# Attention softmax divided and stored per half, the values stage waiting for the half it needs

## The chip, the cores and the metric

The kernel runs on one core of one Trainium2 chip. The metric is the device time of one execution in microseconds (us); the median of the runs is compared.

## The reference

The reference is two graph networks behind one another. The first is two blocks of GATv2 attention over 50,000 nodes of 64 channels and 25,000 edges (sorted by destination) plus one self loop for each node. The second is a message-passing network on the same edges. What matters here is one attention block:

```python
xl = (x @ Wl).reshape(N, H, C)          # H = 4 heads, C = 64
xr = (x @ Wr).reshape(N, H, C)
f = leaky_relu(xl[src] + xr[dst] + (ea @ We).reshape(-1, H, C), 0.2)
logits = einsum('ehc,hc->eh', f, att)
a = exp(logits - segment_max(logits, dst)[dst])
alpha = a / segment_sum(a, dst)[dst]
out = segment_sum(xl[src] * alpha[:, :, None], dst).mean(axis=1) + bias
```

A graph norm and a ReLU stand ahead of each block, and a layer norm ahead of each network.

## The kernel before

The edges are padded to 25,600 and worked on as 50 chunks of 512 (`NCH` and `CH`). Each attention block goes through three stages, and each stage handles all chunks before the next begins.

- **Logits** (`gat_logits`): for each chunk the logits of the four heads go to the DRAM tensor `logits_row`.
- **Softmax** (`gat_softmax`): the logits are read back into tiles `sm_edge`, `sm_both`, `sm_carried` of 128 partitions x (2 halves, 4 heads, 100 edges), so that one partition holds 100 neighbouring edges of a half. VectorE (DVE) runs scans over the edges of a destination in both directions, ScalarE (ACT) takes two exponentials, TensorE (PE) transposes the ends of the rows. At the end VectorE takes the reciprocal of `sm_whole` (L1315) and multiplies `sm_edge` by it (L1316), both over all 800 elements of a partition. ACT then starts two stores to `alpha_row` in DRAM (L1270), one for each half of the edges, and waits for both.
- **Values** (`gat_values`): SyncE (SP) reads `alpha_row` chunk by chunk, each head broadcast over 64 partitions, into a ring of `RING` buffers. It issues four DMAs for `gv_alpha` (L1355), one for `gv_goes_on` (L1357), and one more: `gv_last` (L1359) in block 0, `gv_source_sums` (L1363) in block 1. For a chunk `c` the work is then: `part` on PE (L1370), `weigh` on DVE (L1428), `unite` on PE (L1387), `add_up` on DVE (a scan, L1445), `mix` on PE (L1398 in block 0, L1401 in block 1), the output tile `gv_out` (on ACT, L1502, in block 0; on DVE, `put_out`, L1452, in block 1), and four scatters of 128 rows each by GpSimd (POOL, `scatter_loop`, L1520). Block 0 also multiplies `edge_channels` by `gv_last` (`mark`, L1458). Block 1 also has `found` on PE (L1378) and `base` on DVE (L1435).

Each engine runs its own list of instructions in order; they meet through semaphores. PE's order in the values stage is written out by hand:

```python
part(0)
for c in range(NCH):
    part(c + 1)            # waits for weigh(c - 1)
    if not onward: found(c)    # onward: block 0
    unite(c)               # waits for weigh(c)
    if c: mix(c - 1)       # waits for add_up(c - 1)
```

DVE's order is `weigh(c + 1)`, `add_up(c)`, in block 1 `base(c)` and `put_out(c - 1)`, in block 0 `mark(c - 1)`. In block 1 `add_up(c)` waits for `found(c)` too, as it overwrites what `found` reads.

Between softmax and values all five engines pass a meeting (`meet`: drain, raise a shared semaphore, wait until all have raised it). Further meetings stand between logits and softmax, and after the values of block 0, where `gather_sources` and the second norm begin. The values of block 1 end the program section, with a barrier over all engines. The tiles of the softmax are released before those of the values stage are allocated. SP may refill a buffer of the ring when `weigh` and `mark` (block 0) or `weigh`, `add_up` and the store of `gv_source_sums` (block 1) of the chunk that held it are done.

Of the kernel before, what the change touches and what calls it, by code (L numbers as in the profile page):

```python
# [16 lines left out]
F32 = mybir.dt.float32  # L17
# [22 lines left out]
RG = 2  # L40
# [25 lines left out]
def build(nc, a, out):  # L66
    with ExitStack() as ctx:
# [61 lines left out]
        with gat, ExitStack() as edges:  # L129
# [10 lines left out]
            with programs(nc) as (block, held):  # L140
# [3 lines left out]
                all_met, = sems(held, nc, "softmax0", "met")  # L144
# [10 lines left out]
                gat_softmax(nc, block, held, m, 0)  # L155

                @block.gpsimd
                def _(pool):
                    pool.wait_ge(m["met"], 4)
                    early.close()  # L160

                meet(nc, all_met, "softmax0", block.sync, block.tensor, block.scalar, block.vector, block.gpsimd)
                gat_values(nc, block, held, m, 0, m["T"][1])
                meet(nc, held, "values0", block.sync, block.tensor, block.scalar, block.vector, block.gpsimd)
                m.update(weights[1])
                with ExitStack() as w:
                    gather_sources(nc, block, held, m, w)
# [7 lines left out]
                    gat_softmax(nc, block, held, m, 1)  # L175
                    meet(nc, held, "softmax1", block.sync, block.tensor, block.scalar, block.vector, block.gpsimd)
# [1045 lines left out]
def gat_softmax(nc, block, held, m, b):  # L1222
# [7 lines left out]
    with ExitStack() as ctx:  # L1230
        def rows(name):
            return ctx.enter_context(nc.sbuf_tensor(f"{stage}_{name}", [RT, RG, H, WR], F32))

        L, S, U, F, B, T, X = [rows(n) for n in ("edge", "self", "both", "forward", "backward", "whole", "carried")]
        SF = ctx.enter_context(nc.sbuf_tensor(f"{stage}_tiles_forward", [H, ROWS + 1], F32))
        SB = ctx.enter_context(nc.sbuf_tensor(f"{stage}_tiles_backward", [H, ROWS + 1], F32))
        loaded, ends, carries, shifted, powers, done, written, taken, dv = sems(
            held, nc, stage, "loaded", "ends", "carries", "shifted", "powers", "done", "written", "taken", "dve_chain")
        banks, ident = m["bank"], m["ident"]
        flat = lambda t: t[:, :, :, :].rearrange("t g h p -> t (g h p)")  # L1240

        @block.tensor
        def _(pe):
            for n in range(2):

                pe.wait_ge(ends, 2 * n + 1)
                for g in range(RG):
                    nc.tensor.transpose(banks[4][0:H, g * RT:(g + 1) * RT], F[:, g, :, WR - 1], ident[0:RT, 0:RT])
                    last = nc.tensor.transpose(banks[5][0:H, g * RT:(g + 1) * RT], B[:, g, :, 0], ident[0:RT, 0:RT])
                last.then_inc(carries, 1)  # L1250

                pe.wait_ge(ends, 2 * n + 2)
                for g in range(RG):
                    nc.tensor.transpose(banks[6][0:RT, g * H:(g + 1) * H], SF[:, g * RT:(g + 1) * RT], ident[0:H, 0:H])
                    last = nc.tensor.transpose(banks[7][0:RT, g * H:(g + 1) * H], SB[:, g * RT + 1:(g + 1) * RT + 1], ident[0:H, 0:H])
                last.then_inc(carries, 1)

        @block.scalar
        def _(act):
            for n, to in enumerate((L, U, X)):  # L1260
                for g in range(RG):
                    act.dma_start(to[:, g, :, :], m["logits_row"][n, :, g * RT * WR:(g + 1) * RT * WR]
                                  .rearrange("h (t p) -> t h p", p=WR)).then_inc(loaded, 16)
            act.wait_ge(shifted, 1)
            nc.scalar.activation(flat(S), flat(T), ACT.Exp, scale=-1.0).then_inc(powers, 1)
            act.wait_ge(shifted, 2)
            nc.scalar.activation(flat(L), flat(L), ACT.Exp).then_inc(powers, 1)
            act.wait_ge(done, 1)
            for g in range(RG):
                act.dma_start(m["alpha_row"][:, g * RT * WR:(g + 1) * RT * WR].rearrange("h (t p) -> t h p", p=WR), L[:, g, :, :]  # L1270
                              ).then_inc(written, 16)
            act.wait_ge(written, 16 * RG)

        @block.vector
        def _(dve):
            step = in_order(dve, dv)
            passes = [0]

            def over_destination(n, x, forward, backward, tiles_forward, tiles_backward, inside, op0, op1, mask0, mask1):

                step(nc.vector.tensor_tensor_scan(flat(F), flat(forward), flat(x), 0.0, op0, op1))
                nc.vector.tensor_tensor_scan(flat(B)[:, ::-1], flat(backward)[:, ::-1], flat(x)[:, ::-1],
                                             0.0, op0, op1).then_inc(ends, 1)
                dve.wait_ge(ends, 2 * n + 1)
                step(nc.vector.tensor_tensor(flat(T), flat(F), flat(B), op1))
                if inside:

                    step(nc.vector.tensor_tensor(flat(T), flat(T), flat(x), ALU.subtract))
                dve.wait_ge(carries, 2 * n + 1)
                step(nc.vector.tensor_tensor_scan(SF[:, 1:ROWS + 1], tiles_forward[:, :], banks[4][0:H, 0:ROWS], 0.0, op0, op1))  # L1290
                nc.vector.tensor_tensor_scan(SB[:, 0:ROWS][:, ::-1], tiles_backward[:, :][:, ::-1],
                                             banks[5][0:H, 0:ROWS][:, ::-1], 0.0, op0, op1).then_inc(ends, 1)
                dve.wait_ge(carries, 2 * n + 2)
                for bank, mask in ((banks[6], mask0), (banks[7], mask1)):
                    for r in range(ROWS // RT * H):
                        at, h = divmod(r, H)
                        last = nc.vector.scalar_tensor_tensor(T[:, at, h, :], mask[:, at, :], bank[0:RT, r:r + 1], T[:, at, h, :],
                                                              op0, op1)
                        last.then_inc(taken, 1)
                    passes[0] += RG * H  # L1300
                    dve.wait_ge(taken, passes[0])

            step(nc.vector.memset(SF[:, 0:1], 0.0))
            step(nc.vector.memset(SB[:, ROWS:ROWS + 1], 0.0))
            dve.wait_ge(loaded, 16 * RG * PARTS)
            step(nc.vector.tensor_tensor(flat(L), flat(L), flat(U), ALU.add))
            step(nc.vector.tensor_tensor(flat(L), flat(L), flat(X), ALU.add))
            step(nc.vector.tensor_scalar(flat(U), flat(L), 0.0, None, ALU.max))
            over_destination(0, U, m["nF"], m["nB"], m["nWF"], m["nWB"], False, ALU.add, ALU.max, m["nInF"], m["nInB"])
# [9 lines left out]
def gat_values(nc, block, held, m, b, table):  # L1319
# [4 lines left out]
    with ExitStack() as ctx:  # L1324
# [41 lines left out]
        def _(pe):  # L1366
# [835 lines left out]
```

## Time and profile before

| | |
|---|---|
| median of 3 runs | 2322.02 us (2318.8 to 2326.11) |
| time of the profiled execution | 2320.97 us |
| span of the profiled execution | 2318.9 us |
| PE busy / DVE busy / POOL busy / ACT busy | 70% / 64% / 63% / 37% of the span |
| mean granted clock of TensorE | 0.845 of full speed |

The time of the profiled execution lies 2.1 us above its span, which runs from the first to the last instruction recorded. The shares of busy time are means over stages with different limits, so a change at one place is to be read from the stage in which it stands.

### The profile page before, as it was taken

The numbers are of one execution on the slowest core, as the hardware profiler recorded it, in microseconds if no ns is written. First come the engines' busy times: TensorE is split into PE (matmuls) and PEld (weight loads), VectorE is DVE, ScalarE is ACT, GpSimd is POOL, SyncE is SP. The second block draws the span as 40 slices with busy tenths as digits, with TensorE's granted clock in tenths as the row PEclk, the third lists the DMA queues.
The fourth block names the chain that finished last, engine by engine and source line by source line (L and its number), as shares of the span: only waits on it lengthen the run. The fifth ranks groups of instructions, "written<-read, shape, count | busy, mean of one in ns | idle before, by whom it ended". The sixth has DMA issues, their size and how long they took to land. (4 is left out here: it accounts for less than half of the span.)

```text
span 2318.9 us, 26632 instructions
## 1 busy us (share of the span) xinstructions
PE 1613.7 (70%) x7359; PEld 908.0 (39%) x7359; DVE 1491.4 (64%) x2412; ACT 848.4 (37%) x1466; POOL 1457.1 (63%) x1436
## 2 busy tenths in 40 slices
PE   6618869887299991887854989806777576664345
PEld 6516733332144440222212444404444275653345
DVE  6765578885677673555646655516877576662587
ACT  5403357885000001888850000004545443341025
POOL 7767777772077776777711777757777478777101
PEclk9859989999599995899986999958888877775668
DMA  7826633433255541233322755436666354421667
GB/s 259 275 48 209 230 119 115 118 119 96 63 181 172 153 137 36 79 99 91 98 73 89 223 184 182 138 111 227 236 211 231 98 200 180 176 98 46 287 277 325
DMA packets 199879, 364.64 MB, mean 157 GB/s; under 512 B 60354, under 2 KB 116682, under 8 KB 199614
## 3 DMA queue, kind: packets, MB, share of 16 engines
q1 hardware_dynamic: 130990, 274.49, 34.3%
q0 software_dynamic: 46704, 52.62, 8.7%
q10 hardware_dynamic: 22048, 35.93, 4.6%
q8 instruction: 58, 0.95, 0.2%
q14 instruction: 79, 0.65, 0.1%
HBM read 242.86 MB, written 125.80 MB: 159 GB/s over the span
## 5 line engine op out<-in xcount | busy, mean ns | idle before, releaser
L1520 POOL DMA_INDIRECT table_x<-gv_out,sidx x200 | 194.8, 974 | 163.9 <-ACT gv_out L1502 106.3
L1520 POOL DMA_INDIRECT table_dy<-gv_out,sidx x200 | 194.8, 974 | 158.6 <-DVE gv_out L1452 98.9
L1520 POOL DMA_INDIRECT table_mean<-en_out,sidx x200 | 230.6, 1153 | 94.6 <-issue 59.5
L1774 POOL DMA_INDIRECT en_changes<-table_dy,gidx x200 | 226.3, 1131 | 76.4 <-issue 60.2
L893 POOL DMA_INDIRECT gs_rows<-table_x,gidx x200 | 203.6, 1018 | 72.9 <-issue 60.2
L412 POOL DMA_INDIRECT edge_channels<-in_x,gidx x200 | 205.0, 1025 | 67.5 <-issue 60.2
L412 POOL DMA_INDIRECT edge_channels<-table_x,gidx x200 | 192.1, 960 | 69.2 <-issue 60.7
L1387 PE MATMUL bank<-gv_weighted,wout 128*64 128x512 f32 x400 | 205.7, 639 | 25.8 <-DVE gv_weighted L1428 25.7
L1696 ACT ACTIVATE en_node_hidden<-bank,AB 128x384 f32<-128x384 f32 x66 | 43.9, 665 | 444.2 <-PE bank L1666 442.4
L1022 PE MATMUL bank<-gl_difference,wedge 80*128 80x512 f32 x400 | 200.5, 624 | 0.0
L1014 PE MATMUL bank<-gl_destination,wself 64*128 64x512 f32 x200 | 115.7, 660 | 81.9 <-DVE gl_self L1157 75.8
L1157 DVE SCALAR_TENSOR_TENSOR gl_self<-bank,gl_self 128x512 f32<-128x512 f32 x200 | 134.2, 689 | 47.5 <-PE bank L1022 43.7
L1080 ACT ACTIVATE gl_self<-bank,eem 128x512 f32<-128x512 f32 x200 | 126.6, 684 | 81.4 <-PE bank L1031 78.5
L1428 DVE TENSOR_TENSOR gv_weighted<-bank,gv_alpha 128x1024 f32<-128x1024 f32 x100 | 121.2, 1212 | 30.6 <-DMA gv_last<-last_row 13.9
L1370 PE MATMUL bank<-edge_channels,wdiff 128*128 128x512 f32 x200 | 113.7, 654 | 31.1 <-ACTq L208 31.1
L1445 DVE TENSOR_TENSOR_SCAN edge_channels<-gv_goes_on,edge_channels,bank 64x512 f32<-64x512 bf16 x98 | 124.1, 1267 | 16.5 <-PE bank L1387 16.3
L1150 DVE TENSOR_TENSOR gl_difference<-edge_channels,gl_destination 64x512 f32<-64x512 f32 x100 | 68.2, 682 | 101.5 <-ACT gl_destination L1073 53.3
L1653 PE MATMUL bank<-wmean,en_node_hidden 128*128 128x128 f32 x390 | 97.0, 337 | 46.6 <-DVE en_node_sum L1737 45.8
L1022 PEld LDWEIGHTS bank<-gl_difference,wedge 80*128 80x128 f32 x400 | 68.5, 191 | 136.8 <-issue 133.5
L1014 PE MATMUL bank<-edge_channels,wself 64*128 64x512 f32 x200 | 118.7, 675 | 0.0
L1502 ACT ACTIVATE gv_out<-bank 128x256 f32<-128x256 f32 x50 | 19.2, 384 | 270.7 <-DMA table_x<-gv_out,sidx 208.9
L1031 PE MATMUL bank<-gl_self,att 128*32 128x512 f32 x400 | 109.3, 626 | 3.4 <-DVE gl_self L1157 3.4
(289 smaller groups left out, 3852.2 us busy)
## 6 DMA issues: line engine op xcount, KB each, us to landing
gv_alpha<-alpha_row SPq DMA_DIRECT2D x400, 128.0 KB
h_channels<-in_xT SPq DMA_DIRECT2D x13, 960.0 KB, 7.8
table_x<-h_centred SPq DMA_DIRECT2D x13, 960.0 KB, 4.8
gb_rows<-table_x ACTq DMA_DIRECT2D x13, 960.0 KB, 6.3
table_x<-gb_next ACTq DMA_DIRECT2D x13, 960.0 KB, 8.3
en_node_sum<-in_x SPq DMA_DIRECT2D x13, 960.0 KB
en_node_change<-table_dy SPq DMA_DIRECT2D x13, 960.0 KB
en_node_first<-table_x SPq DMA_DIRECT2D x13, 960.0 KB
```

The source lines that it names most:

```text
L412: pool.indirect_dma_start(m["HT"][:, at:at + C], None, table[:, :], bass.IndirectOffsetOnAxis(ap=m["gidx"][:, t, side:side + 1], axis=0)). ...
L893: pool.indirect_dma_start(m["G"][i % AHEAD][:, j, :], None, m["T"][1][:, :], bass.IndirectOffsetOnAxis(ap=m["gidx"][:, t, 0:1], axis=0)).t ...
L1014: nc.tensor.matmul(z_bank[i % 2][f][:, :], m["wself"][f * C:(f + 1) * C, f * P:(f + 1) * P], of, start=True, stop=False, skip_group_check= ...
L1022: nc.tensor.matmul(z_bank[i % 2][f][:, :], m["wedge"][:, f * P:(f + 1) * P], DA[i % RING][:, :], start=False, stop=True, skip_group_check= ...
L1080: nc.scalar.activation(RS[i % 2][:, f, :], z_bank[i % 2][f][:, :], ACT.Relu, bias=m["eem"][:, f:f + 1]).then_inc(rs, 1)
L1157: nc.vector.scalar_tensor_tensor(RS[i % 2][:, f, :], z_bank[i % 2][f][:, :], 0.0, RS[i % 2][:, f, :], ALU.max, ALU.subtract).then_inc(apar ...
L1370: nc.tensor.matmul(diff_bank[c % 2][:, :], m["wdiff"][:, :], HT[:, c * CH:(c + 1) * CH], start=True, stop=True).then_inc(apart, 1)
L1387: last = nc.tensor.matmul(unit_bank[c % 2][0:C, :], m["wout"][:, f, :], V[c % 2][:, f, :], start=f == 0, stop=f == 1)
L1428: nc.vector.tensor_tensor(V[c % 2][:, :, :], diff_bank[c % 2][:, :].unsqueeze(1).to_broadcast([P, 2, CH]), AL[c % RING][:, :, :], ALU.mult ...
L1445: nc.vector.tensor_tensor_scan(HT[0:C, first:first + CH], CB[c % RING][0:C, :], unit_bank[c % 2][0:C, :], HT[0:C, first - 1:first] if c el ...
L1520: pool.indirect_dma_start(table[:, :], bass.IndirectOffsetOnAxis(ap=m["sidx"][:, t:t + 1], axis=0), OE[k][:, j, :], None, bounds_check=N - ...
L1774: pool.indirect_dma_start(G[p % RING][:, j, :], None, m["DY"][:, :], bass.IndirectOffsetOnAxis(ap=m["gidx"][:, t, 0:1], axis=0)).then_inc( ...
```

## The change

Softmax: the reciprocal and the multiplication run once for each half (400 elements of a partition) in place of once for both. ACT starts the store of a half as soon as that half is multiplied. Each half has a semaphore of its own (`written0`, `written1`).

Values: the meeting between softmax and values is gone. SP waits for the first half ahead of chunk 0 and for the second half ahead of chunk 25 (12,800 edges are 25 chunks). In block 0 the four other engines wait for a semaphore `freed`, which POOL raises once it has released the tiles of earlier stages. In block 1 no wait stands in the meeting's place, and the tiles of `gather_sources` are released ahead of the softmax. The softmax's tiles stay allocated through the values stage. The values ring has five buffers in place of six. On PE `unite(c)` now comes ahead of `found(c)`.

```diff
-                gat_softmax(nc, block, held, m, 0)
-
-                @block.gpsimd
-                def _(pool):
-                    pool.wait_ge(m["met"], 4)
-                    early.close()
-
-                meet(nc, all_met, "softmax0", block.sync, block.tensor, block.scalar, block.vector, block.gpsimd)
-                gat_values(nc, block, held, m, 0, m["T"][1])
+                with ExitStack() as w:
+                    gat_softmax(nc, block, held, m, 0, w)
+
+                    @block.gpsimd
+                    def _(pool):
+                        pool.wait_ge(m["met"], 4)
+                        early.close()
+                        pool.sem_inc(freed, 1)
+
+                    for engine in (block.sync, block.tensor, block.scalar, block.vector):
+
+                        @engine
+                        def _(eng):
+                            eng.wait_ge(freed, 1)
+
+                    gat_values(nc, block, held, m, 0, m["T"][1])
...
-                    gather_sources(nc, block, held, m, w)
+                    rows = w.enter_context(ExitStack())
+                    gather_sources(nc, block, held, m, rows)
...
-                    gat_softmax(nc, block, held, m, 1)
-                    meet(nc, held, "softmax1", block.sync, block.tensor, block.scalar, block.vector, block.gpsimd)
+                    rows.close()
+                    gat_softmax(nc, block, held, m, 1, w)
                     gat_values(nc, block, held, m, 1, m["DY"])
...
-            act.wait_ge(done, 1)
             for g in range(RG):
+                act.wait_ge(done, g + 1)
                 act.dma_start(m["alpha_row"][:, g * RT * WR:(g + 1) * RT * WR].rearrange("h (t p) -> t h p", p=WR), L[:, g, :, :]
-                              ).then_inc(written, 16)
-            act.wait_ge(written, 16 * RG)
+                              ).then_inc(written[g], 16)
+            for g in range(RG):
+                act.wait_ge(written[g], 16)
...
-            step(nc.vector.reciprocal(flat(T), flat(T)))
-            nc.vector.tensor_tensor(flat(L), flat(L), flat(T), ALU.mult).then_inc(done, 1)
+            for g in range(RG):
+                whole, edge = [t[:, g, :, :].rearrange("t h p -> t (h p)") for t in (T, L)]
+                step(nc.vector.reciprocal(whole, whole))
+                nc.vector.tensor_tensor(edge, edge, whole, ALU.mult).then_inc(done, 1)
...
-    RING = 6
+    RING = 5
...
                 if c >= RING:
                     sp.wait_ge(weighted, c - RING + 1)
                     sp.wait_ge(marked if onward else summed, c - RING + 1)
+                for g in range(RG):
+                    if c == g * RT * WR // CH:
+                        sp.wait_ge(m["written"][g], 16)
                 for h in range(H):
...
+                unite(c)
                 if not onward:
                     found(c)
-                unite(c)
                 if c:
                     mix(c - 1)
```

## Rows read from the trace of the kernel before

**Rows 1.** Groups by line, POOL: busy, mean ns | idle before, releasers.
```profile
L1520 POOL DMA_INDIRECT table_x<-gv_out,sidx x200 | 194.8, 974 | 163.9 <-ACT gv_out L1502 106.3 <-issue 57.6
L1520 POOL DMA_INDIRECT table_dy<-gv_out,sidx x200 | 194.8, 974 | 158.6 <-DVE gv_out L1452 98.9 <-issue 59.7
```

**Rows 2.** Timeline, POOL, first scatter of each values stage: start, us [idle before].
```profile
638.54 1.02 POOL L1520 DMA_INDIRECT table_x<-gv_out,sidx  x1 [101.43 <-ACT gv_out L1502]
...
1267.78 1.00 POOL L1520 DMA_INDIRECT table_dy<-gv_out,sidx  x1 [95.53 <-DVE gv_out L1452]
```

**Rows 3.** Timeline, all engines, block 0: softmax's end and values' first chunks.
```profile
610.22 5.15 DVE L1315 RECIPROCAL sm_whole<-sm_whole 128x800 f32<-128x800 f32 x1
615.40 0.99 DVE L1316 TENSOR_TENSOR sm_edge<-sm_edge,sm_whole 128x800 f32<-128x800 f32 x1
616.42 0.93 ACTq L1270 DMA_DIRECT2D alpha_row<-sm_edge  x2
620.65 2.38 SPq L1355 DMA_DIRECT2D gv_alpha<-alpha_row  x4
620.73 3.69 PE L1370 MATMUL bank<-edge_channels,wdiff 128*128 128x512 f32 x4 [15.62 <-ACTq L208]
...
627.21 1.23 DVE L1428 TENSOR_TENSOR gv_weighted<-bank,gv_alpha 128x1024 f32<-128x1024 f32 x1 [10.82 <-DMA gv_last<-last_row]
...
628.49 3.67 PE L1387 MATMUL bank<-gv_weighted,wout 128*64 128x512 f32 x4 [4.08 <-DVE gv_weighted L1428]
...
632.10 2.08 PE L1370 MATMUL bank<-edge_channels,wdiff 128*128 128x512 f32 x2
...
636.11 1.10 PE L1398 MATMUL bank<-wrow,edge_channels 128*128 128x64 f32 x8
```

**Rows 4.** Timeline, all engines, block 1: the same stretch.
```profile
1247.08 0.93 ACTq L1270 DMA_DIRECT2D alpha_row<-sm_edge  x2
1251.18 2.37 SPq L1355 DMA_DIRECT2D gv_alpha<-alpha_row  x4
...
1251.27 3.78 PE L1370 MATMUL bank<-edge_channels,wdiff 128*128 128x512 f32 x4 [15.51 <-ACTq L208]
...
1254.98 1.41 PE L1378 MATMUL bank<-wmean,edge_channels 64*128 64x64 f32 x8
...
1257.74 1.93 PE L1387 MATMUL bank<-gv_weighted,wout 128*64 128x512 f32 x4 [1.35 <-DVE gv_weighted L1428]
...
1260.66 1.10 PE L1378 MATMUL bank<-wmean,edge_channels 64*128 64x64 f32 x8
...
1265.04 1.26 DVE L1445 TENSOR_TENSOR_SCAN edge_channels<-gv_goes_on,edge_channels,bank 64x512 f32<-64x512 bf16 x1
...
1266.54 0.40 DVE L1452 TENSOR_TENSOR gv_out<-bank,biasb 128x256 f32<-128x256 f32 x1
```

**Rows 5.** Groups by line and shape, DVE: two shorter instructions of the split kinds.
```profile
L1170 DVE TENSOR_TENSOR gl_centred<-edge_channels,gl_rows 128x256 f32<-128x256 f32 x50 | 21.4, 428 | 1.7
...
L1760 DVE RECIPROCAL en_node_rows<-en_node_rows 128x30 f32<-128x30 f32 x13 | 4.3, 332 | 4.2 <-ACT en_node_rows L1721 4.2
```

**Rows 6.** The tile alpha_row: time from issue to landing of its stores.
```profile
DMA to landing us min/median/max: 2.9/3.1/3.3
```

**Rows 7.** Windows: length, busy us of PE, PEld, DVE, ACT, POOL, granted clock, DMA share, GB/s.
```profile
606.00:620.70 14.70, 0.00 (x0) 0.00 (x0) 10.26 (x16) 0.00 (x0) 0.00 (x0) 0.50 0.10 28
624.00:624.50 0.50, 0.42 (x1) 0.00 (x0) 0.00 (x0) 0.00 (x0) 0.00 (x0) 0.80 0.58 209
634.00:634.50 0.50, 0.50 (x2) 0.29 (x2) 0.00 (x0) 0.00 (x0) 0.00 (x0) 0.56 0.77 252
1255.50:1256.00 0.50, 0.50 (x5) 0.50 (x5) 0.00 (x0) 0.00 (x0) 0.00 (x0) 0.83 0.69 221
```

**Rows 8.** Timeline, DVE, block 0, running stage: mark of chunk 7, weigh of chunk 12.
```profile
670.85 0.69 DVE L1458 TENSOR_TENSOR edge_channels<-bank,gv_last 128x512 f32<-128x512 f32 x1 [0.68 <-PE bank L1407]
...
681.39 1.21 DVE L1428 TENSOR_TENSOR gv_weighted<-bank,gv_alpha 128x1024 f32<-128x1024 f32 x1
```

More of the change, by code:

```diff
@@ L143, in build @@
                 early = ExitStack()
-                all_met, = sems(held, nc, "softmax0", "met")
+                freed, = sems(held, nc, "early", "freed")
                 gn0 = norm_begin(nc, block, early, m, "gn0", a["gn_weight"][0:1, :], a["gn_bias"][0:1, :], a["gn_mean_scale"][0:1, :])
@@ L1219, in _, with gat_softmax @@
                 set_apart(i)
-def gat_softmax(nc, block, held, m, b):
+def gat_softmax(nc, block, held, m, b, ctx):
     stage = f"sm{b}"
[L1230 to L1267, printed above, removed]
-            act.wait_ge(done, 1)
-            for g in range(RG):
-                act.dma_start(m["alpha_row"][:, g * RT * WR:(g + 1) * RT * WR].rearrange("h (t p) -> t h p", p=WR), L[:, g, :, :]
-                              ).then_inc(written, 16)
-            act.wait_ge(written, 16 * RG)
[L1274 to L1309, printed above, removed]
-            dve.sem_inc(shifted, 1)
-            nc.vector.tensor_tensor(flat(L), flat(L), flat(T), ALU.subtract).then_inc(shifted, 1)
-            dve.wait_ge(powers, 2)
-            over_destination(1, L, m["cF"], m["cB"], m["wF"], m["wB"], True, ALU.mult, ALU.add, m["inF"], m["inB"])
-            step(nc.vector.tensor_tensor(flat(T), flat(T), flat(S), ALU.add))
-            step(nc.vector.reciprocal(flat(T), flat(T)))
-            nc.vector.tensor_tensor(flat(L), flat(L), flat(T), ALU.mult).then_inc(done, 1)
@@ new lines, in rows @@
+    def rows(name):
+        return ctx.enter_context(nc.sbuf_tensor(f"{stage}_{name}", [RT, RG, H, WR], F32))
+    L, S, U, F, B, T, X = [rows(n) for n in ("edge", "self", "both", "forward", "backward", "whole", "carried")]
+    SF = ctx.enter_context(nc.sbuf_tensor(f"{stage}_tiles_forward", [H, ROWS + 1], F32))
+    SB = ctx.enter_context(nc.sbuf_tensor(f"{stage}_tiles_backward", [H, ROWS + 1], F32))
+    loaded, ends, carries, shifted, powers, done, taken, dv = sems(
+        held, nc, stage, "loaded", "ends", "carries", "shifted", "powers", "done", "taken", "dve_chain")
@@ new lines, in gat_softmax, with _ @@
+    m["written"] = written = pair(held, nc, stage, "written")
+    banks, ident = m["bank"], m["ident"]
+    flat = lambda t: t[:, :, :, :].rearrange("t g h p -> t (g h p)")
+    @block.tensor
+    def _(pe):
+        for n in range(2):
+            pe.wait_ge(ends, 2 * n + 1)
+            for g in range(RG):
+                nc.tensor.transpose(banks[4][0:H, g * RT:(g + 1) * RT], F[:, g, :, WR - 1], ident[0:RT, 0:RT])
+                last = nc.tensor.transpose(banks[5][0:H, g * RT:(g + 1) * RT], B[:, g, :, 0], ident[0:RT, 0:RT])
+            last.then_inc(carries, 1)
+            pe.wait_ge(ends, 2 * n + 2)
+            for g in range(RG):
+                nc.tensor.transpose(banks[6][0:RT, g * H:(g + 1) * H], SF[:, g * RT:(g + 1) * RT], ident[0:H, 0:H])
+                last = nc.tensor.transpose(banks[7][0:RT, g * H:(g + 1) * H], SB[:, g * RT + 1:(g + 1) * RT + 1], ident[0:H, 0:H])
+            last.then_inc(carries, 1)
```

50 lines of the change are left out of this document (added).

## The prediction, made before the changed kernel ran

> **What bounds the kernel now.** I read the groups by line first. POOL's scatters are the thing to see there [rows 1]: in each values stage 200 of them take 194.8 us, and POOL's idle time before them is 163.9 and 158.6 us. The timeline of POOL [rows 2] puts 101.43 and 95.53 us of that ahead of the very first scatter. What remains is 62.5 and 63.1 us, of which 57.6 and 59.7 are "issue", 0.29 us between one scatter and the next. So from its first scatter to its last POOL hardly waits for anybody (under 5 us in 200 scatters): the stage lasts from the first scatter about 194.8 + 62.5 = 257 us, 5.15 us per chunk, and its end moves with its first scatter and with nothing else. Behind block 0's values stands a meeting of all engines, behind block 1's a barrier, so an earlier end is passed on to all that follows.
>
> The gain per block is therefore one number: by how much the first scatter comes earlier. The timeline of the start [rows 3, 4] gives the chain to it: reciprocal, multiplication, store of alpha, meeting, SP's loads of chunk 0, `weigh(0)`, then PE's `unite(0)`, `part(2)`, `unite(1)`, `mix(0)`, the output tile, the scatter. The last view is the granted clock of TensorE in windows [rows 7], because PE has just idled when this chain reaches it.
>
> **The split.** The reciprocal takes 5.15 us on 800 elements [rows 3] and 0.33 on 30 [rows 5], that is 6.26 ns for each further element, so 400 take about 2.65. The multiplication takes 0.99 us on 800 and 0.43 on 256: 400 take about 0.58. With 0.03 between them the first half is ready 3.26 us after 610.22, at 613.48 in place of 616.39: 2.91 earlier. Exact halves, the other bound, would give 3.07. I take 2.91, as short instructions have a fixed part. The second half is ready at about 616.75, 0.36 later than everything was before. That is hidden: DVE's next instruction, `weigh(0)`, waits for loads until past 623. Without that cover it would cost 0.36 per block.
>
> **The store and the meeting.** From the first store's issue to SP's first load 4.23 us passed in block 0 and 4.10 in block 1 [rows 3, 4]. In it lie the issue of the second store, its landing, and the meeting. Now SP needs one store's landing, 3.1 us (2.9 to 3.3) [rows 6], and some 0.05 to go on. That takes off 1.08 and 0.95. SP's first load comes 2.91 + 1.08 = 3.99 us earlier in block 0 (at 616.66) and 3.86 in block 1 (at 1247.32); bounds 3.7 to 4.3 from the landings and the exact halves.
>
> What waits behind the new wait on SP: all loads of the ring, `gv_goes_on` and the like too, in the same order as before, so the 6.56 us from SP's first load to `weigh(0)` [rows 3] stay. The wait for the second half stands at chunk 25, over 100 us after its store: nothing. POOL raises `freed` when it has nothing else to do, some 100 us ahead of its first scatter [rows 2]: nothing. ACT still waits for both stores, about 619.8, and its first output copy comes after 630.
>
> One thing collides: the second store is now issued at about 616.8, into SP's first loads. Both stores together used 0.10 of the DMA engines over 14.7 us [rows 7], 0.73 us of them all for one store. While the loads run the engines are busy 0.58 of the time [rows 7], so there is room. Between 0 and 0.7 per block I take 0.15.
>
> **Block 0, PE.** `part(0)` and `part(1)` now run as soon as the softmax's transposes are through. PE then idles until `unite(0)`, at 628.49 - 3.99 = 624.5. It was at half clock before as well: 3.67 us for the four passes [rows 3], against 1.93 in block 1 [rows 4]. So up to there all shifts by 4.0. Then the time of the rise matters. The rows at half clock (0.50, which is 1.2 GHz) turn to full (2.4 GHz) at 624.20, 634.44 and 1255.67, worked out of the mean of each window [rows 7]. The bursts of matmuls ahead of them began at 620.73, 628.49 and 1251.27 [rows 3, 4]: 3.5, 5.95 and 4.4 us. I take the middle one, 4.4. `unite(0)` at half clock hands over after 3.61 us (628.49 to 632.10), so `part(2)` starts at 628.1. At full clock `part` and `unite` take 2.92 together (1257.74 to 1260.66 [rows 4]), 1.06 and 1.86; at half clock `part` takes 2.0 [rows 3]. With the rise at 628.9, `part(2)` ends at 629.55 and `unite(1)` at 631.4, where `mix(0)` starts. It started at 636.11: 4.7 us earlier. A rise after 3.5 gives 5.1, one after 5.95 gives 4.0.
>
> **Block 1, PE.** Here it was different. `found(0)` lay between `part(1)` and `unite(0)`, kept PE busy from 1251.27 to 1256.39, and the clock rose at 1255.67 under it; after a gap of 1.35 us `unite(0)` ran at full clock, 1.93 us [rows 4, 7]. Now the parts run before the stores, `found(0)` stands behind `unite(0)`, and PE comes to `unite(0)` from a long idle stretch: 1257.74 - 3.86 = 1253.88, at half clock. It hands over at 1257.49. With the rise 4.4 us in, at 1258.28, `found(0)` (1.03 at full clock, twice that at half) ends at 1258.92, `part(2)` and `unite(1)` at 1261.84, `found(1)` (1.10) at 1262.94. `add_up(1)` waits for it, and `put_out(0)` starts 1.50 after `add_up(1)` [rows 4]: 1264.47 in place of 1266.54, 2.1 us earlier of the 3.86. A rise after 3.5 gives 2.5, after 5.95 gives 1.3. That is a cost of the reorder: at full clock throughout, `found(1)` would be done before `add_up(1)` could start anyway, and all 3.86 would arrive.
>
> The rows show what idling does: after a wait of 4.08 us `unite(0)` was slow, after 1.35 fast [rows 3, 4]. The Trainium skill, in TensorE: Matmul & The Clock Gate, section "Loop structure matters more than you think", has the rule: matmuls that follow a long wait for a DMA run cold. By that, block 1 yields the 2.1 us and not the 3.86, and the sum is 6.5 us; without it, 8.3.
>
> **The ring of five.** A buffer of block 0 is refilled after the `mark` of the chunk that held it. For chunk 12 that is now chunk 7, whose `mark` ends at 671.54; `weigh(12)` starts at 681.39 [rows 8]. That leaves 9.85 us for a load that takes 6.56 from first issue to use [rows 3]: nothing lost, 3.3 us in hand. In block 1 a buffer is free earlier still, after `add_up` and `base`. In the running stage the order of `unite` and `found` costs nothing, as POOL sets the pace at 5.15 us.
>
> **Sum.** 4.7 + 2.1 - 0.3 = 6.5 us. From the profiled execution's own 2320.97 (span 2318.9) that is 2314.5. The median shown is 1.05 above this execution, so I say 2315.5. The bounds above make it 4.5 to 8 us: 2314.0 to 2317.5.
>
> **Rivals.**
>
> - *Full gain*: PE comes to `unite(0)` of block 1 at full clock, or the rise falls early enough. Then 4.7 + 3.86 = 8.6 us, 2313.4. For it: the clock stayed up over 1.35 us. Against it: the idle stretch is now over 10 us, and in all of 606.00 to 620.70 the clock stood at 0.50 [rows 7].
> - *Late clock*: it stays low in block 1 through `unite(1)` and `found(1)`. Then `found(0)` 2.06, `part(2)` 2.0, `unite(1)` 3.61, `found(1)` 2.06 put `found(1)`'s end at 1267.2 and the output at 1268.75, 2.2 us later than before; with 4.0 of block 0 the sum is 1.8: 2320.2. For it: 5.95 us passed once. Against it: it would take a rise over 8 us into the burst, and the three bursts shown needed 3.5 to 5.95.
> - *Given back*: POOL starts earlier and then waits, because loads or PE set the pace of the first chunks; 2322. Against it: apart from the first wait POOL waited for its output tile under 5 us in a stage [rows 1, 2].
> - *Slower, by the ring*: loads take longer than 9.85 us while scatters and loads share the DMA engines. `weigh(12)` then waits. POOL's pace breaks where five chunks at 5.15 us (25.75) don't hold the load plus the 13.5 us from `weigh` to `mark` of one chunk (681.39 to 671.54 + 5 x 4.67): from 12.2 us of load on. Each us beyond costs 0.2 per chunk, 10 in 50 chunks, so from 13.6 us on in one block the kernel is slower by over 7. Against it: twice 6.56 would be needed.
>
> **Chances.** The forecast (4.5 to 8 us) 0.58, full gain 0.12, late clock 0.10, given back 0.14, the ring 0.06. About 0.3% (7 us) is what a measurement can tell from no change, and the three runs shown lie within 7.3 us. The forecast is right below it. Faster by over 0.3%: full gain 0.12 and the upper part of the forecast 0.30, so 0.42. Within 0.3%: 0.28 + 0.10 + 0.14 = 0.52. Slower: 0.06. The range takes in full gain and late clock, with the scatter of the runs: 2311.5 to 2320.5.
>
> **What would show it.** Right: two reciprocals of about 2.65 us each; SP's first load about 3.1 us behind the first store; `unite(0)` of block 1 near 3.6 us for four passes; POOL's first scatter 4.7 us earlier against the softmax's start in block 0, some 2 in block 1, and POOL without further waits. Wrong: `weigh` waiting for loads beyond chunk 2 (the ring); a first load delayed by the second store; `unite(0)` of block 1 at 1.9 us.

## The result, and the profile of the changed kernel

| | before | changed |
|---|---|---|
| median of 20 runs each | 2322.43 us | 2318.19 us |
| lowest to highest | 2313.84 to 2333.64 | 2307.68 to 2322.58 |
| time and span of the profiled execution | 2320.97 / 2318.9 us | 2321.43 / 2319.5 us |

The ratio of changed to before is 0.9975, with a 95% interval of 0.9963 to 0.9987: 5.8 us faster, between 3.0 and 8.6. A second series (12 runs of the changed kernel) gave 0.9986 (0.9971 to 1.0), 3.3 us, with an interval that touches no change. So the kernel became a little faster, by 0.14% to 0.25% in the two series, less than the 0.3% named ahead. The 6.5 us of the forecast lie inside both intervals.

The profiled execution of the changed kernel is not the faster one, and a first lesson lies there. Its first logits are read back by the softmax of block 0 at 578.50 us, in the kernel before at 574.75, and nothing ahead of that was edited. Two more executions of the changed kernel, told of below, have 578.76 and 578.53 there, one more of the kernel before has 575.77. Other kernels with the same work ahead of this mark lie anywhere from 575.23 (e9) to 579.91 (e7, which differs from the kernel before in one line of the values stage). So a total time holds some us that come from elsewhere, in these profiles more from kernel to kernel than from execution to execution, and more runs of the same two kernels need not take them out. Why the kernels differ there stays open. So I count from a mark inside the stage: the start of the first reciprocal (610.22 and 1240.87 before). The timeline of block 0 of the changed kernel, all engines (columns: start, length in us, engine, line, operation):

```profile
614.14 2.65 DVE L1326 RECIPROCAL sm_whole<-sm_whole 128x400 f32<-128x400 f32 x1
616.83 0.57 DVE L1327 TENSOR_TENSOR sm_edge<-sm_edge,sm_whole 128x400 f32<-128x400 f32 x1
...
617.43 3.55 ACTq L1278 DMA_DIRECT2D alpha_row<-sm_edge  x2
...
620.06 2.39 SPq L1369 DMA_DIRECT2D gv_alpha<-alpha_row  x4
...
627.18 1.23 DVE L1442 TENSOR_TENSOR gv_weighted<-bank,gv_alpha 128x1024 f32<-128x1024 f32 x1 [6.61 <-DMA gv_last<-last_row]
...
628.46 3.67 PE L1401 MATMUL bank<-gv_weighted,wout 128*64 128x512 f32 x4 [15.72 <-DVE gv_weighted L1442]
...
632.06 2.07 PE L1384 MATMUL bank<-edge_channels,wdiff 128*128 128x512 f32 x2
...
635.92 1.10 PE L1412 MATMUL bank<-wrow,edge_channels 128*128 128x64 f32 x8
...
638.34 1.01 POOL L1534 DMA_INDIRECT table_x<-gv_out,sidx  x1 [102.56 <-ACT gv_out L1516]
```

Set against [rows 3]: SP's first load comes 5.92 us after the reciprocal's start in place of 10.43, 4.5 earlier. The loads then take 7.12 in place of 6.56. `unite(0)` is as slow as before, and the first scatter comes at 24.20 in place of 28.32 [rows 2]: 4.1 us gained. Block 1, the same stretch:

```profile
1243.40 2.65 DVE L1326 RECIPROCAL sm_whole<-sm_whole 128x400 f32<-128x400 f32 x1
...
1246.70 3.58 ACTq L1278 DMA_DIRECT2D alpha_row<-sm_edge  x2
...
1249.79 2.37 SPq L1369 DMA_DIRECT2D gv_alpha<-alpha_row  x4
...
1256.14 1.22 DVE L1442 TENSOR_TENSOR gv_weighted<-bank,gv_alpha 128x1024 f32<-128x1024 f32 x1 [6.31 <-DMA gv_goes_on<-goes_on_row]
...
1257.42 3.67 PE L1401 MATMUL bank<-gv_weighted,wout 128*64 128x512 f32 x4 [15.57 <-DVE gv_weighted L1442]
...
1261.03 1.58 PE L1392 MATMUL bank<-wmean,edge_channels 64*128 64x64 f32 x8
...
1262.53 1.12 PE L1384 MATMUL bank<-edge_channels,wdiff 128*128 128x512 f32 x2
...
1263.59 1.93 PE L1401 MATMUL bank<-gv_weighted,wout 128*64 128x512 f32 x4
...
1265.45 1.10 PE L1392 MATMUL bank<-wmean,edge_channels 64*128 64x64 f32 x8
...
1266.69 1.27 DVE L1459 TENSOR_TENSOR_SCAN edge_channels<-gv_goes_on,edge_channels,bank 64x512 f32<-64x512 bf16 x1 [1.32 <-PE bank L1392]
...
1268.20 0.41 DVE L1466 TENSOR_TENSOR gv_out<-bank,biasb 128x256 f32<-128x256 f32 x1
...
1269.43 1.00 POOL L1534 DMA_INDIRECT table_dy<-gv_out,sidx  x1 [98.78 <-DVE gv_out L1466]
```

SP's first load comes at 6.39 in place of 10.31 [rows 4], 3.9 earlier, against 4.5 in block 0. The first scatter comes at 26.03 in place of 26.91: 0.9 gained. Three us are lost on the way, and three things are seen there. The loads take 6.35 us where they took 5.28, `unite(0)` takes 3.67 where it took 1.93, and `add_up(1)` waits 1.32 us for `found(1)` on PE. The granted clock in windows (length, busy us of PE, PEld, DVE, ACT, POOL, clock, DMA share, GB/s) shows PE idle at half clock through the loads, and the rise only under `found(0)`:

```profile
1249.79:1256.14 6.35, 0.00 (x0) 0.00 (x0) 0.05 (x1) 0.00 (x0) 0.00 (x0) 0.50 0.71 174
1257.50:1261.00 3.50, 3.50 (x4) 0.66 (x4) 1.23 (x1) 0.00 (x0) 0.00 (x0) 0.50 0.64 204
1261.00:1262.50 1.50, 1.50 (x9) 1.44 (x8) 0.00 (x0) 0.00 (x0) 0.00 (x0) 0.65 0.66 186
```

POOL is still what lasts through the stage; the groups of its scatters, against [rows 1], differ by 0.6 us in block 0 and 1.6 in block 1 once the first wait (102.56 and 98.78) is taken off; what the 1.6 are is told in the last section:

```profile
L1534 POOL DMA_INDIRECT table_x<-gv_out,sidx x200 | 194.4, 972 | 165.6 <-ACT gv_out L1516 107.1 <-issue 58.5
L1534 POOL DMA_INDIRECT table_dy<-gv_out,sidx x200 | 194.4, 972 | 163.4 <-DVE gv_out L1466 102.7 <-issue 60.7
```

### The profile page after: what moved, and what is told of

Its sections match the earlier page's. It is cut to its first block and busy times, and to the rows that moved or that the text cites. A ratio compares the mean times of both kernels' runs of the same rounds, so it can differ in the third digit from the quotient of the medians.

```text
span 2319.5 us, 26629 instructions
## 1 busy us (share of the span) xinstructions
PE 1622.3 (70%) x7359; PEld 911.9 (39%) x7359; DVE 1494.2 (64%) x2416; ACT 847.6 (37%) x1466; POOL 1448.6 (62%) x1436
## 5 line engine op out<-in xcount | busy, mean ns | idle before, releaser
L1401 PE MATMUL bank<-gv_weighted,wout 128*64 128x512 f32 x400 | 211.0, 653 | 52.1 <-DVE gv_weighted L1442 52.1
L1401 PEld LDWEIGHTS bank<-gv_weighted,wout 128*64 128x64 f32 x400 | 49.7, 145 | 200.3 <-issue 124.4
```

The lines of the kernel that those rows point to most:

```text
L1401: last = nc.tensor.matmul(unit_bank[c % 2][0:C, :], m["wout"][:, f, :], V[c % 2][:, f, :], start=f == 0, stop=f == 1)
```

## The experiments

All marks in one table, in us: SP's first load from the start of the first reciprocal, the loads (from there to `weigh(0)`), the length of `unite(0)`, and the first scatter from the reciprocal. Block 0 / block 1, one profiled execution each.

| kernel | first load | loads | unite(0) | first scatter |
|---|---|---|---|---|
| before | 10.43 / 10.31 | 6.56 / 5.28 | 3.67 / 1.93 | 28.32 / 26.91 |
| before, again | 10.15 / 10.43 | 6.82 / 5.34 | 3.51 / 3.68 | 27.03 / 28.49 |
| changed | 5.92 / 6.39 | 7.12 / 6.35 | 3.67 / 3.67 | 24.20 / 26.03 |
| changed, again | 5.78 / 6.23 | 7.06 / 6.19 | 3.68 / 3.67 | 24.01 / 28.97 |
| changed, third | 6.16 / 6.24 | 7.33 / 6.27 | 3.67 / 3.67 | 23.99 / 27.85 |
| e1 second store held | 5.90 / 6.34 | 6.61 / 5.37 | 3.43 / 3.67 | 23.84 / 26.92 |
| e2 PE waits, order undone | 5.69 / 6.36 | 7.48 / 6.23 | 3.68 / 3.35 | 23.73 / 24.17 |
| e3 whole reciprocal | 8.89 / 9.06 | 6.55 / 5.28 | 3.60 / 3.67 | 25.59 / 27.23 |
| e4 meeting kept | 9.73 / 9.45 | 6.89 / 5.34 | 3.41 / 3.57 | 26.58 / 27.51 |
| e5 ring of four | 5.76 / 6.05 | 7.09 / 6.17 | 3.67 / 3.67 | 23.65 / 27.49 |
| e6 warm and late | 5.99 / 5.99 | 6.44 / 5.52 | 1.93 / 2.91 | 23.77 / 23.27 |
| e7 before, reordered | 10.46 / 10.22 | 6.82 / 5.28 | 3.68 / 2.66 | 28.33 / 29.81 |
| e8 clock kept up | 5.89 / 6.30 | 6.60 / 5.29 | 1.93 / 1.93 | 22.28 / 22.95 |
| e9 order undone | 6.28 / 6.15 | 7.17 / 6.25 | 3.46 / 3.68 | 23.45 / 24.97 |

**e1: the second store out of the loads' way.** ACT starts it after `weigh(1)`, from its list of the values stage. In block 0 ACT then also waits for both stores to land, ahead of its first output tile.

```diff
-        for g in range(RG):
-            act.wait_ge(done, g + 1)
-            act.dma_start(... L[:, g, :, :]).then_inc(written[g], 16)
-        for g in range(RG):
-            act.wait_ge(written[g], 16)
+        store(act, 0)
...
+                act.wait_ge(weighted, 2)      # values stage, ACT
+                m["store"](act, 1)
```

> Marks are counted from the start of the first reciprocal of a block. Changed kernel: from SP's first load to weigh(0) 7.12 us in block 0 and 6.35 in block 1, where the kernel before had 6.56 and 5.28. Theory (the second store of alpha runs into the first loads and delays them): with that store held until weigh(1) is done the two go back to about 6.6 and 5.3, and the first scatter comes 0.5 us (block 0) and 1 us (block 1) earlier than the changed kernel's 24.2 and 26.0. Rival (the loads are slower for another reason, such as the ring or where the tiles lie): 7.1 and 6.35 stay.

The loads went back to 6.61 and 5.37 us. The timeline of block 1 has SP's first load and `weigh(0)` (reciprocal at 1241.33):

```profile
1247.67 1.09 SPq L1369 DMA_DIRECT2D gv_alpha<-alpha_row  x2
...
1253.04 1.23 DVE L1442 TENSOR_TENSOR gv_weighted<-bank,gv_alpha 128x1024 f32<-128x1024 f32 x1 [5.28 <-DMA gv_goes_on<-goes_on_row]
```

So the second store delays the first loads, by 0.5 us in block 0 and 1.0 in block 1. The first scatter did not follow: in block 0 it came at 23.84, held by ACT's own wait (see e6), in block 1 at 26.92, not near 25. The clock rose 8.7 us after `unite(0)` began there, after 4.6 in the first execution of the changed kernel. One microsecond of loads is less than what the clock does.

**after_again, after_third: the changed kernel twice more.** No edit.

> The changed kernel once more, beside the other one, on one chip. Theory (when the clock rises under unite(0) differs from one execution to the next, all else is fixed): SP's first load again at 5.9 and 6.4 us from the first reciprocal and loads again 7.1 and 6.3, within 0.4; the first scatter differs from 24.2 and 26.0 by up to 1.5 with the time of the rise. Ratio to the kernel before again 0.997 to 0.998. Rival (the first execution was a chance in more than the clock): first load or loads differ by over 0.5.

> The changed kernel a third time, for block 1's first scatter (26.03 and 28.97 us from the first reciprocal so far). Theory (it swings with the time of the clock's rise, found(0) among the matmuls that go before it): anywhere from 25.5 to 29.5, with unite(1) at 1.9 us where it is early and over 2.5 where it is late; block 0 within 23.5 to 24.3. Rival (28.97 was a single event): 26.0 within 0.3.

First load and loads repeat within 0.4 us, as does the first scatter of block 0 (24.20, 24.01, 23.99). Block 1 gives 26.03, 28.97 and 27.85, a spread of 2.9 where 1.5 was expected. PE's timeline of block 1 in the second execution, and its clock:

```profile
1253.67 3.67 PE L1401 MATMUL bank<-gv_weighted,wout 128*64 128x512 f32 x4 [15.38 <-DVE gv_weighted L1442]
1257.27 1.97 PE L1392 MATMUL bank<-wmean,edge_channels 64*128 64x64 f32 x8
1259.17 2.07 PE L1384 MATMUL bank<-edge_channels,wdiff 128*128 128x512 f32 x2
1261.17 3.68 PE L1401 MATMUL bank<-gv_weighted,wout 128*64 128x512 f32 x4
1264.78 1.28 PE L1392 MATMUL bank<-wmean,edge_channels 64*128 64x64 f32 x8
```

```profile
1257.50:1261.00 3.50, 3.50 (x10) 2.05 (x10) 1.53 (x2) 0.00 (x0) 0.00 (x0) 0.50 0.68 188
1261.00:1264.75 3.75, 3.75 (x5) 0.75 (x4) 1.23 (x1) 0.00 (x0) 0.00 (x0) 0.50 0.77 228
1264.75:1265.25 0.50, 0.50 (x4) 0.47 (x3) 0.00 (x0) 0.00 (x0) 0.00 (x0) 0.57 0.47 166
```

PE is busy without a break from 1253.67, yet the clock stays at 0.50 until about 1265.2, 11.5 us. `unite(1)` then takes 3.68 us in place of 1.93, and the first scatter is later than in the kernel before. That is the late clock of the rivals. In the third execution the clock rises 9.0 us in, under `unite(1)`, which takes 2.65.

**before_again: the base.**

> The kernel before once more, for its own marks. Theory (with found(0) ahead of unite(0) the time of the clock's rise matters little): first scatter of block 0 at 28.3 us from the first reciprocal within 0.8, of block 1 at 26.9 within 0.8. Rival (block 1 swings here as widely as in the changed kernel): off by over 1.5 in block 1, so that 26.9 is no base for the comparison.

The rival holds here: 28.49 in block 1, 1.6 off. In this execution the kernel before did not reach full clock under `found(0)`, and although PE was idle for only 0.85 us ahead of `unite(0)`, that ran at half clock:

```profile
1255.69 1.97 PE L1378 MATMUL bank<-wmean,edge_channels 64*128 64x64 f32 x8
1258.51 3.68 PE L1387 MATMUL bank<-gv_weighted,wout 128*64 128x512 f32 x4 [0.85 <-DVE gv_weighted L1428]
1262.11 2.08 PE L1370 MATMUL bank<-edge_channels,wdiff 128*128 128x512 f32 x2
```

Block 0 gave 27.03. So one profile of before was a thin base. The means over two executions of before are 27.7 and 27.7, over three of the changed kernel 24.1 and 27.6. Block 0 gains 3.6 us, block 1 some 0.1. With two and three executions and spreads of 1.6 and 2.9 us in block 1, this 0.1 can't be told from 1 or 2.

**e2: PE waits for the first half, found ahead of unite again.**

```diff
+            pe.wait_ge(m["written"][0], 16)
             part(0)
...
-                unite(c)
                 if not onward:
                     found(c)
+                unite(c)
```

> PE waits for the first half's store ahead of part(0), and found(c) stands ahead of unite(c) again; all else as changed. Theory (block 1 loses its gain because PE comes to unite(0) at half clock): unite(0) of block 1 takes 1.9 us in place of 3.67 for its four passes, and the first scatter comes at about 24.2 us from the first reciprocal in place of 26.0; block 0 stays at 24.2 within 0.7. The whole kernel gains some 2 us on the changed one, about 0.9967 of the kernel before. Rival (the clock is hidden behind the loads, the lateness comes from the loads alone): unite(0) is faster and the first scatter stays within 0.4 of 26.0.

The first scatter of block 1 came at 24.17, as expected, but not by the path expected: the clock had risen at 1251.4 under `found(0)`, PE then idled 2.3 us for the load, the clock fell just behind the start of `unite(0)`, and this took 3.35 us.

```profile
1250.69 1.43 PE L1392 MATMUL bank<-wmean,edge_channels 64*128 64x64 f32 x8
1254.45 3.35 PE L1401 MATMUL bank<-gv_weighted,wout 128*64 128x512 f32 x4 [2.34 <-DVE gv_weighted L1443]
```

What is left to explain the gain is that `found(0)` no longer stood between `unite(0)` and `part(2)`, and that the clock was up again 3.8 us after `unite(0)` began. The whole kernel came to 0.9974 (0.9958 to 0.9989), not to the 0.9967 expected: the 2 us don't show against the changed kernel's 0.9975.

**e9: only the order undone.** The softmax's second transposes go to spare columns of the first ones' banks, so `found(0)` can run right after the parts.

```diff
-                nc.tensor.transpose(banks[6][0:RT, g * H:(g + 1) * H], SF...
+                nc.tensor.transpose(banks[4][0:RT, ROWS + g * H:ROWS + (g + 1) * H], SF...
...
-                unite(c)
                 if not onward:
                     found(c)
+                unite(c)
```

> The changed kernel with found(c) ahead of unite(c) again, and the parts still early: the softmax's second transposes go to spare columns of the banks of the first ones, so that found(0) may run at once. Theory (in block 1 found(0) behind unite(0) lies in the chain and puts off the clock's rise): unite(0) still 3.67 us, first scatter of block 1 at 24.2 to 25.5 us from the first reciprocal (changed kernel 26.0 and 29.0 in two executions); block 0 as changed, 23.6 to 24.2. Rival (only the clock at unite(0) counts, the order does not): 26 or more.

PE in block 1 (reciprocal at 1237.64, first scatter at 24.97):

```profile
1236.17 1.13 PE L1392 MATMUL bank<-wmean,edge_channels 64*128 64x64 f32 x8
1251.32 3.68 PE L1401 MATMUL bank<-gv_weighted,wout 128*64 128x512 f32 x4 [14.02 <-DVE gv_weighted L1442]
1254.93 2.01 PE L1384 MATMUL bank<-edge_channels,wdiff 128*128 128x512 f32 x2
1256.87 1.10 PE L1392 MATMUL bank<-wmean,edge_channels 64*128 64x64 f32 x8
1257.90 1.93 PE L1401 MATMUL bank<-gv_weighted,wout 128*64 128x512 f32 x4
```

`unite(0)` is at half clock as in the changed kernel, and still the scatter comes 1.1 to 4.0 us earlier than in its three executions. Against the first of these `unite(0)` began only 0.3 us earlier, and the clock rose 5.4 us after that, later than the 4.6 there, so some 0.7 us of the 1.1 are the order's. How much of the rest is the order and how much the swing of the clock, one execution can't say.

**e7: the order alone, on the kernel before.** The one line of the diff, `unite(c)` ahead of `found(c)`.

> The kernel before with one line moved: unite(c) ahead of found(c). Theory (found(0) between the parts and unite(0) kept the clock up and was hidden; behind unite(0) it lies in the chain): unite(0) of block 1 takes over 3 us in place of 1.93, the first scatter of block 1 comes 1 to 2 us later than 26.9 from the reciprocal; block 0 unchanged at 28.3 within 1. Rival (the order is free, as DVE waits for loads): 26.9 within 0.3.

29.81 in block 1, later than both executions of before (26.91, 28.49), block 0 at 28.33. The sign is the theory's, and the size is 1.3 to 2.9 us, but it is one execution against two that lie 1.6 apart, so it points the same way as e9 and shows little alone. `unite(0)` took 2.66 us and not over 3, as the clock had been up and fell under it.

**e3 and e4: the lost meeting alone, the split alone.** The meeting of e4 is one of four engines; POOL is left out.

```diff
-        for g in range(RG):
-            whole, edge = [t[:, g, :, :].rearrange("t h p -> t (h p)") for t in (T, L)]
-            step(nc.vector.reciprocal(whole, whole))
-            nc.vector.tensor_tensor(edge, edge, whole, ALU.mult).then_inc(done, 1)
+        step(nc.vector.reciprocal(flat(T), flat(T)))                                       # e3
+        nc.vector.tensor_tensor(flat(L), flat(L), flat(T), ALU.mult).then_inc(done, RG)
...
+    meet(nc, held, "softmax0", block.sync, block.tensor, block.scalar, block.vector)       # e4, and softmax1
     gat_values(...)
```

> One reciprocal and one multiplication over both halves again, both stores started behind it; no meeting, SP waits per half, as changed. Theory (the split is worth 2.9 us per block on the path): SP's first load at 8.9 to 9.3 us from the reciprocal's start in place of 5.9 and 6.4; the second store now lies ahead of the loads, so these take 6.6 and 5.3 again; first scatter at about 26.6 in block 0 and 27.9 in block 1. Rival (the split is hidden, the lost meeting gives all): first scatter stays at 24.2 and 26.0.

> The split and the stores per half as changed, but SP, PE, ACT and DVE meet ahead of the values stage again (ACT after both stores have landed). Theory (split and separate waits only pay together): SP's first load at 10.2 to 10.6 us from the first reciprocal, as before the change (10.4), none of the 2.9 us of the split arrives; loads to weigh(0) 6.6 and 5.3; first scatter 28.0 to 28.5 in block 0, 27 to 29 in block 1. Rival (the split alone moves the first load): 7.5 us.

First load at 8.89 and 9.06 without the split, at 9.73 and 9.45 with the meeting. Before it was near 10.3, with both edits near 6.1. So the lost meeting alone takes off 1.3 us, the split alone 0.7, both together 4.2: a half that is ready early is worth its 2.9 us only if somebody waits for that half. In e3 the loads are back at 6.55 and 5.28, as the second store is out before them, a second sign for e1. In e4 nothing was expected to arrive, and 0.7 did: the second store started 6.5 us after the reciprocal in place of 6.7, and each store landed 2.6 to 2.7 us after its issue, against 2.9 to 3.3 before, where the two were issued together. The first scatters, 25.59 and 26.58 in block 0 where 26.6 and at least 28.0 were expected, came earlier than by the first load alone; the clock rose 3.4 and 3.0 us after `unite(0)` began there.

**e5: a ring of four.** `RING = 4`.

> The changed kernel with a ring of four. Theory (five has about 3 us in hand, four about -1.4 in the first chunks and none at POOL's pace): weigh waits 1 to 3 us for loads in some chunks, the stage from first to last scatter of block 0 grows by 0 to 5 us over 256.5; block 1, whose buffers come free sooner, not at all. Rival (the ring has been short already at five): over 10 us in block 0. Rival (loads come far ahead of use anyway): no wait of weigh beyond chunk 3, 256.5 stays.

`weigh` now waits for its loads ("issue" in the groups of DVE; the first line is the ring of four, the second the changed kernel):

```profile
L1442 DVE TENSOR_TENSOR gv_weighted<-bank,gv_alpha 128x1024 f32<-128x1024 f32 x100 | 121.7, 1217 | 75.6 <-issue 54.4 <-DMA gv_last<-last_row 10.0 <-DMA gv_goes_on<-goes_on_row 7.4
```

```profile
L1442 DVE TENSOR_TENSOR gv_weighted<-bank,gv_alpha 128x1024 f32<-128x1024 f32 x100 | 121.1, 1211 | 19.0 <-DMA gv_last<-last_row 9.9 <-DMA gv_goes_on<-goes_on_row 8.1 <-PE bank L1384 1.0
```

There are 33 waits of up to 2.9 us, all in block 0, and its stage lasts 255.6 us from first to last scatter, against 256.1 to 256.5; up to 5 us more had been expected. POOL sets the pace, the waits cost nothing. Five buffers are free of cost, with room below.

**e6 and e8: what is left to win.** e6 joins e1 and e2 and puts two spare matmuls (one in block 1) ahead of `unite(0)`.

```diff
+                if c == 0:
+                    for n in range(FILL):                       # e6: 2 in block 0, 1 in block 1
+                        nc.tensor.matmul(banks[7][:, :], m["wdiff"][:, :], HT[:, 0:CH], start=True, stop=True)
                 unite(c)
```

> On the changed kernel: PE waits for the first half's store ahead of part(0), found stands ahead of unite again, two spare matmuls of 512 columns (one in block 1) into a bank that nobody reads stand between the parts and unite(0), and the second store of alpha waits for weigh(1). Theory (what the gain lost is the clock at unite(0), found(0) in the chain and the second store in the loads): unite(0) runs four passes in 1.9 us in both blocks; first scatter at about 22.2 us from the first reciprocal in block 0 and 23.0 in block 1 (changed kernel 24.2 and 26.0, before 28.3 and 26.9); the whole kernel at about 0.9957 of the kernel before. Rival (the loads of the first chunks set the first scatter anyway): not below 23.7 in both blocks.

0.9961 (0.9947 to 0.9975). Block 1 came at 23.27, though `unite(0)` took 2.91 us there and not the 1.9 expected: the clock rose only under it. Block 0 stayed at 23.77, though `unite(0)` took 1.93: a wait of my own held it. ACT waited for the second store's landing ahead of its first output tile (as in e1, whose block 0 stayed at 23.84):

```profile
634.35 0.38 ACT L1529 ACTIVATE gv_out<-bank 128x256 f32<-128x256 f32 x1 [35.43 <-DMA alpha_row<-sm_edge]
```

e8 puts that wait at the end of ACT's list. PE runs spare matmuls behind the softmax's transposes and again from the first half's store on, with an idle stretch of 2.2 us (block 0) and 3.8 us (block 1) between.

```diff
             part(0)
+            part(1)
+            spare(5)
+            pe.wait_ge(m["written"][0], 16)
...
+                if c == 0:
+                    spare(FILL)                                 # 6 in block 0, 5 in block 1
                 unite(c)
```

> As e6_warm_and_late, with two things mended: in block 0 ACT no longer waits for the second store's landing ahead of its output tiles, and PE runs spare matmuls (5 behind the parts, without a wait; 6, in block 1 5, behind the first half's store) so that it has hardly a gap from the softmax's transposes to unite(0). Theory (the first scatter is set by SP's first load, the loads, and PE at full clock): unite(0) 1.93 us in both blocks, first scatter at 22.2 to 22.8 us from the first reciprocal in block 0 and 22.6 to 23.2 in block 1 (before 28.3 and 26.9), sum some 10 us, about 0.9957 of the kernel before. Rival (the spare matmuls come too late or the clock falls in the gaps): unite(0) over 3 us in one block, scatter above 23.5 there.

PE in block 1 (reciprocal at 1239.41):

```profile
1245.73 1.97 PE L1393 MATMUL bank<-wmean,edge_channels 64*128 64x64 f32 x8 [3.81 <-DMA alpha_row<-sm_edge]
1247.63 6.11 PE L1427 MATMUL bank<-edge_channels,wdiff 128*128 128x512 f32 x10
1253.67 1.93 PE L1402 MATMUL bank<-gv_weighted,wout 128*64 128x512 f32 x4
1255.53 1.12 PE L1385 MATMUL bank<-edge_channels,wdiff 128*128 128x512 f32 x2
```

The clock fell in the idle stretch all the same and was up again 3.4 and 2.9 us ahead of `unite(0)`, which ran at full clock in both blocks. First scatter at 22.28 and 22.95, both as expected, and 0.9959 (0.9944 to 0.9975). By the ratio nothing that ran was faster, though its interval does not part it from e6 and overlaps that of the changed kernel.

## Why the prediction came out, and where it missed

The time, 2318.19, lies in the range of 2311.5 to 2320.5 and moved the way that was forecast. It lies outside the 2314.0 to 2317.5 that the terms were to give. The wider range held full gain and late clock as well, so that the number fell into it says little for the terms, and some luck is in it: the kernels differ by several us ahead of the first edited stage. The gain is 4.2 us between the medians, 5.8 by the ratio and 3.3 in the second series, where 6.5 was forecast. By the marks the two blocks gain 3.6 + 0.1. Split at the start of `unite(0)`, which comes 1.3 us after `weigh(0)` begins, the means over the executions of both kernels are, in us:

| | block 0, forecast | block 0, measured | block 1, forecast | block 1, measured |
|---|---|---|---|---|
| start of `unite(0)` | 3.8 earlier | 3.9 earlier | 3.7 earlier | 3.1 earlier |
| way from there to the first scatter | 0.7 shorter | 0.3 longer | 1.8 longer | 3.0 longer |
| first scatter | 4.55 earlier | 3.6 earlier | 1.95 earlier | 0.1 earlier |

Of the 2.8 us that are missing 1.3 lie behind `unite(0)` of block 1, 1.0 behind that of block 0, and 0.6 in the start of `unite(0)` of block 1. Two small slips of the sum: the low ends of its terms add up to 3.9 and not to 4.5, and the times of full gain and late clock leave out the 0.3 that the forecast takes off. Point by point:

- *The end moves with the first scatter.* Held: first to last scatter 256.1 to 256.5 us in block 0 of the changed kernel, 256.0 and 256.3 before. In block 1 it is 257.4 to 259.3 against 255.8 and 256.9; POOL waits for no data there, the difference is one stall of its own, told of below.
- *The split.* Held: 2.65 and 0.57 us per half.
- *Store and meeting.* Held in block 1, first load at 6.2 to 6.4, forecast 6.44. In block 0 it came at 5.8 to 6.2, earlier than forecast, and that is luck: it makes up for the next term.
- *The second store in the loads*, 0.15 per block. Mis-sized: 0.5 and 1.0 (e1). "There is room" was read from one window of half a microsecond with a share of 0.58; the same rows show 0.77 and 0.69 in two others. What a store adds to the one load that is waited for isn't in such a share.
- *Block 0, PE*, 4.7. It gave 4.1 between the two first profiles and 3.6 between the means. The rise came 4.2 to 5.6 us after `unite(0)` began, forecast 4.4, and in the second execution of before it came after 3.2 in place of 5.95, which moved the base by 1.3.
- *Block 1, PE*, 2.1. This is the term that fell shortest. The mechanism named held: PE comes to `unite(0)` at half clock in all three executions, and `found(0)` lies in the chain (e9, and e7 in its sign). Between the first two profiles the size held too: the way from `unite(0)` to the scatter grew by 2.0, forecast 1.8, and most of what is missing there (0.9 gained, 1.95 forecast) are the 1.1 us that the loads took longer. In the means it grew by 3.0. The size rested on "the rise 4.4 us in", with 3.5 and 5.95 as bounds, out of three bursts of which one had `found(0)` in it. In the three executions the rise came 4.6, 11.5 and 9.0 us in. So the rival *late clock*, given 0.10, is near what two of three executions of block 1 show, while its time (2320.2) assumed a base in which the clock was up. In the second execution of before it was not, and there `unite(0)` was slow after a wait of 0.85 us, so "after 1.35 fast" was no rule.
- *The ring.* Held, by e5 with more room than forecast.
- *Rivals.* Full gain and a ring too short are out. Given back by waits for data it was not; the stall of POOL in block 1 took 1 to 3 us more than before.

The rule of the Trainium skill that was weighed (TensorE: Matmul & The Clock Gate, "Loop structure matters more than you think": matmuls behind a long wait for a DMA run cold) agrees with the trace in all executions of the changed kernel, 3.67 us for `unite(0)` of block 1 each time, against 1.93 in e8, where PE ran for 7.9 us up to `unite(0)`. It was right to let it speak against the change. A slow `unite(0)` is no proof of a long wait, though: in the second execution of before it took 3.68 us after 0.85.

## What to carry to other kernels

As long as one engine paces a stage from its first instruction to its last and does the same work, the stage is shortened only at its start, so follow the chain to that first instruction, and look there at the clock of TensorE after the idle time, and at what a transfer started early runs into. A price that hangs on when the clock rises needs several executions, of the kernel before too: one profile gave 26.91 for a mark that was 28.49 in the next. Work that doesn't depend on the awaited data belongs ahead of the wait, not behind it (with `found(0)` there, in e9, the scatter came 1.1 to 4.0 us earlier than in the changed kernel's three executions).

## What the runs showed of the hardware

The time that the clock takes to rise spread more widely than expected, and differently in the two blocks. In block 0 it rose 3.0 to 5.95 us after `unite(0)` began, wherever it was down there and PE ran on without a gap. In the bursts of block 1 in which a `found` began within the first 4 us it took 3.6 to 12.3 us (the longest with a gap of 0.85 us in it), in seven of thirteen over 7.5. In five of the other six it rose while the first `found` ran. What parts the early rises from the late ones was not tried and stays open.

The clock also fell after shorter gaps than the 4.08 us of the prediction: in e2 PE was idle for 2.3 us, and the clock was down 0.4 us behind the start of `unite(0)`.

POOL stalls once in each of these stages, at the 114th of 200 scatters, with nothing to wait for. It did so in all kernels, for 1.7 to 5.4 us. Two of them, from block 1 of the changed kernel's first and third executions:

```profile
1417.38 0.97 POOL L1534 DMA_INDIRECT table_dy<-gv_out,sidx  x1 [3.96 <-issue]
```

```profile
1418.89 0.97 POOL L1534 DMA_INDIRECT table_dy<-gv_out,sidx  x1 [5.40 <-issue]
```

In block 1 the wait was 2.0 and 2.7 us in the two executions of before, 2.8 in e7, and 3.5 to 5.4 in the three of the changed kernel. Of the experiments on the changed kernel e2 to e6 and e9 had 3.2 to 4.2, e1 2.1 and e8 2.6. In block 0 it was 1.7 to 3.0 in all. So it is mostly longer in block 1 with the change; what it is, and whether the change has a part in it, stays open. It moves the end of the stage by as much as the edits at its start do.
